# Batch-norm statistics aggregated in advance, layer norms by halves, and the attention of one sequence begun during the normalisation of the other

### Which function is being tuned?

```python
def _batchnorm(x, gamma, beta):                       # over all 16 * 512 rows
    return (x - mean(x, 0)) * rsqrt(var(x, 0) + EPS) * gamma + beta

x = _layernorm(x + L0(x))                             # eight Euler steps with adj
# L1, two batch norms
agg = einsum('nm,bmd->bnd', A_hat, x).reshape(-1, 128)
h = relu(_batchnorm(agg @ W1.T + b1, g1, be1))        # 256 columns
x = _layernorm(x + _batchnorm(h @ W2.T + b2, g2, be2))
# L2, causal attention
scores = where(causal, q @ k.T / sqrt(128) + adj, NEG)
x = _layernorm(x + softmax(scores) @ v @ Wo)
# L3: two graph products with adj, then four LSTMs over windows of 1 to 4 rows
x = _layernorm(x + L3(x, adj))
```

### What does the change do?

- Batch norm: when 7 and 13 sequences are counted, VectorE aggregates them into a mean and a variance, and scales the variance by the number of rows, so that with a count written once they stand as one more set of statistics. The last aggregate reads 4 sets (two halves in one set, and the last three sequences) in place of 16.
- Each of the two 128-column halves of the first norm has its own aggregate, power and fold. The fold has one step less behind the power.
- The products with W1 signal each half, and VectorE counts the last sequences in another order.
- Layer norms 2 and 3 go by halves: statistics, power and scaling for two of the four row blocks at a time; the halves of the second lie in two banks.
- In the attention, sequence 0's queries, scores and values come before sequence 1 is turned. ScalarE applies the second batch norm to sequence 1 (it was VectorE).
- The copies of the third layer's matrix (`Th`, `Tl`) are taken from the time between the W1 and W2 products to the attention. Filler products are cut in number and width.
- The third layer's input is rounded block by block, and TensorE takes each block as it comes.

```diff
+FOLDS = ((0, 7), (7, 13))
+LAST = 13
+        fin = sb("fin", [P, 3, 1 + B - LAST, 6])
...
# GpSimd
+            for f, (a, z) in enumerate(FOLDS):
+                pool.memset(fin[:, :, 0, 3 * f:3 * f + 1], float((z - a) * N)).then_inc(s["c_const"], 1)
...
-            pool.tensor_scalar(bve[:, 0:2], bmv[:, 0:2, 1], EPS, None, ALU.add).then_inc(s["bn_ve"], 1)
-            pool.tensor_tensor(brs[:, 0:2], bve[:, 0:2], mhalf[:, 0:2], ALU.pow).then_inc(s["bn_rs"], 1)
+            for h in range(HT):
+                batch_norm_scale(h)      # the same two operations on one column
...
# VectorE
-            for h in range(HT):
-                dve.bn_aggr(bmv[:, h, :], bst1[:, h, :, :].rearrange("p b k -> p (b k)")).then_inc(s["bn_ag"], 1)
+            def partial(columns, f, n):
+                a, z = FOLDS[f]
...
+                for c in columns:
+                    raw = bst1[:, c, a:z, :] if c < HT else bst2[:, a:z, :]
+                    dve.bn_aggr(fin[:, c, 0, 3 * f + 1:3 * f + 3], raw.rearrange("p b k -> p (b k)"))\
+                       .then_inc(s["bn_pre"], 1)
+                dve.wait_ge(s["bn_pre"], before + len(columns))
+                sums = fin[:, columns[0]:columns[-1] + 1, 0, 3 * f + 2]
+                dve.tensor_scalar(sums, sums, float((z - a) * N), None, ALU.mult).then_inc(s["bn_pre"], 1)
+            def whole(c, n):
...
+                dve.bn_aggr(bmv[:, c, :], fin[:, c, :, :].rearrange("p b k -> p (b k)")).then_inc(s["bn_ag"], 1)
...
             for h in range(HT):
+                minus_mean(h, b1c[:, h:h + 1])
+                fold(h, g1c[:, h:h + 1], be1c[:, h:h + 1])
-            for k in range(NT):
-                dve.wait_ge(s["t_cp"], k + 1)
-                sub(Th[:, k, :], Tl[:, k, :], adjT[:, k, :], "t_lo")
...
+            for b in range(OWN):
+                for half in range(2):
+                    at_ = slice(2 * half, 2 * half + 2)
+                    dve.wait_ge(s["a_t1"], 2 * b + half + 1)
+                    half_stats(second_half(b, half), stats[:, b, at_], mv[:, b, at_], 2 * b + half + 1)
+                for half in range(2):
+                    at_ = slice(2 * half, 2 * half + 2)
+                    dve.wait_ge(s["l_rs"], 2 * b + half + 1)
+                    normalised(rows4(x2s[:, b, :])[at_], second_half(b, half), mv[:, b, at_], rstd[:, b, at_],
+                               s["a_x2"])
...
# the masks; behind them, after the copies of the turned weights, the blocks 1 to 3
+                if b == 0:
+                    third_matrix_low(0)
...
# ScalarE
-            for k in range(NT):
-                copy(Th[:, k, :], adjT[:, k, :], "t_cp")
...
+            turned_second(0)
+            queries(0)
+            values(0)
+            turned_second(1)
+            exponents(0, 0, 1)
+            queries(1)
+            exponents(0, 1, NT)
+            exponents(1, 0, NT)
...
# TensorE
-            keep_clock(3)
+            keep_clock(1)
...
-            keep_clock(3)
-            turn_second(0).then_inc(s["a_t2"], 1)
-            turn_second(1).then_inc(s["a_t2"], 1)
-            queries(0)
-            queries(1)
+            keep_clock(2, P)
+            turn_second(0, 1)            # a filler of 128 columns behind each of its four turns
+            keep_clock(1, P)
+            queries(0)
+            values(0)
+            pe.wait_ge(s["a_qT"], 1)
+            scores(0, 0, 1)
+            turn_second(1, 0)
+            scores(0, 1, 3)
+            queries(1)
+            scores(0, 3, NT)
+            pe.wait_ge(s["a_qT"], 2)
+            scores(1, 0, NT)
+            turn_weights(0)
+            values(1)
+            turn_weights(1)
...
# TensorE, third layer
-                pe.wait_ge(s_hi, n)
                 for k in range(NT):
+                    pe.wait_ge(s_hi, blocks * (n - 1) + min(k + 1, blocks))
                     pe.matmul(dst, hi[:, k * P:(k + 1) * P], Th[:, k, :], start=(k == 0), stop=False)
```

More of the change, by code:

```diff
@@ L217, in build @@
         y2 = sb("y2", [P, OWN, N])
-        bst1 = sb("bst1", [P, HT, B, 6])
-        bst2 = sb("bst2", [P, B, 6])
+        bst1 = sb("bst1", [P, HT, LAST, 6])
+        bst2 = sb("bst2", [P, LAST, 6])
         bmv = sb("bmv", [P, 3, 2])
@@ L450, in _, with batch_norm_scale @@
                              s["ln_ag"], 4 * g + t + 1, s["ln_ve"], s["ln_rs"])
-            pool.wait_ge(s["bn_ag"], 2)
-            pool.tensor_scalar(bve[:, 0:2], bmv[:, 0:2, 1], EPS, None, ALU.add).then_inc(s["bn_ve"], 1)
-            pool.wait_ge(s["bn_ve"], 1)
-            pool.tensor_tensor(brs[:, 0:2], bve[:, 0:2], mhalf[:, 0:2], ALU.pow).then_inc(s["bn_rs"], 1)
+            def batch_norm_scale(c):
+                pool.wait_ge(s["bn_ag"], c + 1)
+                pool.tensor_scalar(bve[:, c:c + 1], bmv[:, c:c + 1, 1], EPS, None, ALU.add).then_inc(s["bn_ve"], 1)
+                pool.wait_ge(s["bn_ve"], c + 1)
+                pool.tensor_tensor(brs[:, c:c + 1], bve[:, c:c + 1], mhalf[:, 0:1], ALU.pow)\
+                    .then_inc(s["bn_rs"], 1)
+            for h in range(HT):
+                batch_norm_scale(h)
             pool.wait_ge(s["ld_adjm"], 16)
@@ L473, in _ @@
                 for b in range(OWN):
-                    inv_sqrt(out_v[:, b, :], (ve, ve2)[n][:, b, :], var[:, b, :, 1], EPS, s["l_ag"],
-                             OWN * n + b + 1, s["l_ve"], s["l_rs"])
+                    for half in range(2):
+                        at_ = slice(2 * half, 2 * half + 2)
+                        inv_sqrt(out_v[:, b, at_], (ve, ve2)[n][:, b, at_], var[:, b, at_, 1], EPS, s["l_ag"],
+                                 2 * (OWN * n + b) + half + 1, s["l_ve"], s["l_rs"])
             most = SKIPS - 1
@@ L667, in gcn @@
                 if live(b):
-                    act.wait_ge(s["n_w1"], b + 1)
+                    act.wait_ge(s["n_w1"], HT * (b + 1))
                     for h in range(HT):
-                        if b == B - 1 and h:
+                        if b == B - 1:
+                            act.wait_ge(s["n_st"], HT * b + h + 1)
+                        elif b == B - 2 and h:
                             act.wait_ge(s["n_st"], HT * b + 1)
@@ L689, in hidden @@
                 for h in range(HT):
+                    if t == 0:
+                        act.wait_ge(s["bn_sc"], 2 * (h + 1))
                     act.activation(r1[:, u, h, :], y1[:, h, bass.ds(t, 1), :].rearrange("p b n -> p (b n)"),
@@ L701, in _, with turned_second, queries, values @@
             act.activation(dscr[:, 0:1], mhalf[:, 0:1], ACT.Exp)
+            for k in range(2):
+                copy(Th[:, k, :], adjT[:, k, :], "t_cp")
             batch_norms_done(act)
[L704 to L707, removed]
+            act.activation(zs[:, 1, :], y2[:, 1, :], ACT.Identity, scale=bsc[:, 2:3], bias=bsh[:, 2:3])\
+               .then_inc(s["a_z1"], 1)
+            for k in range(2, NT):
+                copy(Th[:, k, :], adjT[:, k, :], "t_cp")
+            def turned_second(b):
+                for half in range(2):
+                    act.wait_ge(s["a_t2"], 2 * b + half + 1)
+                    copy(x2T[:, b, 2 * P * half:2 * P * (half + 1)], ps[:, 4 * b + 3 - half, 0:2 * P], "a_x2T")
+            def queries(b):
                 act.wait_ge(s["a_q"], b + 1)
                 copy(qT[:, b, :], ps[:, 4 * b, :], "a_qT")
-            for b in range(OWN):
-                for n, k in enumerate(ROWORDER):
+            def values(b):
+                act.wait_ge(s["a_v"], b + 1)
+                copy(vs[:, b, :], ps[:, 4 * b + 3, :], "a_vs")
+            def exponents(b, a, z):
+                for n, k in list(enumerate(ROWORDER))[a:z]:
                     bank, c = ROWPACK[k]
@@ L717, in _ @@
                                    accum_out=es[:, b, k:k + 1]).then_inc(s["a_p"], 1)
-            for b in range(OWN):
[L720 to L729, removed]
+            turned_second(0)
[6 more added lines that the diff above has]
+            exponents(1, 0, NT)
+            act.wait_ge(s["a_pt"], 1)
+            copy(pT[:, 0, 2, 0:256], ps[:, 2, 0:256], "a_pts")
+            values(1)
+            act.wait_ge(s["a_pt"], 2)
+            copy(pT[:, 1, 0, :], ps[:, 4, :], "a_pts")
+            copy(pT[:, 1, 2, 0:256], ps[:, 6, 0:256], "a_pts")
+            for b in range(OWN):
+                for k in range(NT):
+                    act.wait_ge(s["a_x3"], NT * b + k + 1)
+                    copy(x3h[:, b, k * P:(k + 1) * P], xn[:, k, b, :], "k_hi")
             for b in range(OWN):
@@ L786, in norm_stats @@
                 ins_.then_inc(s_ag, 1)
[L788 to L792, removed]
             dve.wait_ge(s["ld_w"], 16)
@@ L1131, in gcn @@
                 if live(b):
-                    for h in range(HT) if b < B - 1 else (1, 0):
-                        if b == B - 1 and h:
-                            dve.wait_ge(s["n_w1"], B)
+                    for h in range(HT) if b != B - 2 else (1, 0):
+                        if b == B - 1:
```

(169 more changed lines are left out.)

28 lines of the change are left out of this document (9 added, 19 removed).

### What does the profiler show before the change?

The page is one execution under the profiler, slowest core; times in us unless marked ns, Lnnn a source line. Parts: engine busy times, 40 slices in busy tenths (PEclk is TensorE's granted clock), DMA queues, the critical chain, the costliest instruction groups (busy, mean ns, idle before and its releaser), DMA issues.

```text
span 518.6 us, 6455 instructions; the slowest of 8 cores (516.3 to 518.6 us)
## 1 busy us (share of the span) xinstructions
PE 495.3 (96%) x2310; PEld 404.7 (78%) x2310; DVE 298.5 (58%) x789; ACT 220.6 (43%) x454; POOL 43.2 (8%) x74
## 2 busy tenths in 40 slices
PE   2799999999999999999999999999999999999995
PEld 1488999989889899898998987888874445766884
DVE  3969745445474444564545668766667355623565
ACT  3662222212142322352122514676658845246764
POOL 0400000000030000200001201100001001200004
PEclk9899999999999999999999999999999999999999
DMA  7301111201101101011000000014003000010001
GB/s 235 91 2 40 42 40 42 66 16 40 42 0 42 40 2 59 24 40 42 0 2 0 1 0 2 1 23 140 1 1 94 7 1 1 2 41 1 0 1 41
DMA packets 15536, 16.43 MB, mean 32 GB/s; under 512 B 1168, under 2 KB 11024, under 8 KB 15504
## 3 DMA queue, kind: packets, MB, share of 16 engines
q1 hardware_dynamic: 15504, 16.02, 10.3%
HBM read 14.97 MB, written 0.52 MB: 30 GB/s over the span
## 4 chain that ended last, share of the span: by engine, by line
PE 86%; DVE 6%; ACT 3%; DMA 1%; POOL 1%; issue 1%; POOLq 0%; SPq 0%; DVEq 0%
PE banks L1369 16%; PE banks L1368 16%; PE banks L1367 16%; PE banks L1470 6%; PE banks L1472 5%; PE banks L1471 5%; PE banks L1578 5%; PE banks L1710 5%; PE banks L1394 5%; ACT wide L755 2%; DMA Cb<-in_L_gnn_alpha_train 1%; PE banks L1618 1%; PE banks L1362 1%; PE banks L1735 1%; DVE Mn L824 1%
## 5 line engine op out<-in xcount | busy, mean ns | idle before, releaser
L1369 PE MATMUL banks<-Eh,Vl 128*128 128x384 f32 x192 | 64.3, 335 | 0.0
L1367 PE MATMUL banks<-Eh,Vh 128*128 128x384 f32 x192 | 64.3, 335 | 0.0
L1368 PE MATMUL banks<-El,Vh 128*128 128x384 f32 x192 | 64.2, 335 | 0.0
L1369 PE MATMUL banks<-Mh,xl 128*128 128x512 f32 x128 | 50.1, 391 | 0.0
L1367 PE MATMUL banks<-Mh,xh 128*128 128x512 f32 x128 | 50.1, 391 | 0.0
L1368 PE MATMUL banks<-Ml,xh 128*128 128x512 f32 x128 | 50.0, 391 | 0.0
L969 DVE TENSOR_TENSOR S<-banks,Cb 128x256 f32<-128x256 f32 x64 | 27.1, 423 | 37.4 <-PE banks L1369 37.4
L494 ACT ACTIVATE S2h<-S 128x512 fp32r<-128x512 f32 (+1 forms) x19 | 10.7, 565 | 80.5 <-DVE xn L971 80.5
L551 ACT ACTIVATE xn<-xn,znm,zrs 128x128 f32<-128x128 f32 x64 | 26.4, 483 | 34.5 <-DVE znm L944 34.5
L494 ACT ACTIVATE Vh<-banks 128x512 fp32r<-128x512 f32 x32 | 19.2, 599 | 45.5 <-PE banks L1369 45.5
L774 DVE TENSOR_TENSOR Vl<-banks,Vh 128x512 fp32r<-128x512 f32 x32 | 22.1, 691 | 27.8 <-ACT Vh L494 27.8
(11 more groups left out here) (242 smaller groups left out, 1068.3 us busy)
## 6 DMA issues: line engine op xcount, KB each, us to landing
xs<-in_x SPq DMA_DIRECT2D x16, 256.0 KB, 2.7
xsT<-in_xT SPq DMA_DIRECT2D x16, 256.0 KB, 3.0
LW<-in_lw SPq DMA_DIRECT2D x4, 512.0 KB, 7.5
adjT<-in_adjT SPq DMA_DIRECT2D x4, 256.0 KB, 7.6
adj_rows<-in_adj SPq DMA_DIRECT2D x4, 256.0 KB, 7.8
adjm<-in_adj SPq DMA_DIRECT2D x1, 1024.0 KB, 6.8
spare<-xn SPq DMA_DIRECT2D x16, 32.0 KB, 1.9
early<-in_later SPq DMA_DIRECT2D x1, 384.0 KB, 6.5
```

The costliest lines, as they stand in the source:

```text
L1367: pe.matmul(dst, lh, rh, start=(k == 0), stop=False)
L1368: pe.matmul(dst, lh, rl, start=False, stop=False)
L1369: mm = pe.matmul(dst, ll, rh, start=False, stop=(k == len(pairs) - 1))
```

### What were the times without the change?

| what | value |
|---|---|
| time, median of 3 | 520.2 us (519.76 to 526.94) |
| the profiled execution: its time, and span of its slowest core | 520.43 us, 518.6 us |
| PE, DVE, ACT, POOL busy in the span | 96%, 58%, 43%, 8% |
| granted TensorE clock, mean of each core | 0.995 to 0.998 |
| first graph layer to its last W1 products, 330.0 to 386.7 us | PE busy 56.65 us, DVE 35.51, clock 1.00 |
| up to the first W2 product, 386.7 to 393.8 us | PE busy 5.95 us, DVE 5.15, clock 1.00 |
| W2 products, 393.8 to 421.5 us | PE busy 27.69 us, ACT 25.11, clock 1.00 |
| second batch norm, 421.5 to 425.1 us | PE busy 2.59 us, DVE 2.49, clock 1.00 |
| second layer norm and attention, 425.1 to 445.0 us | PE busy 19.78 us, DVE 10.76, clock 1.00 |
| third layer norm, 445.0 to 456.0 us | PE busy 9.36 us, DVE 8.05, clock 1.00 |

### What happened to the run time?

Faster: a run takes 0.84% less time than it did.

The changed kernel takes 515.77 us (515.48 to 515.91), against 520.31 us for the kernel before on the same chip: a ratio of 0.9916, 95% interval 0.9904 to 0.9928, so it is faster by 4.5 us. The span of the slowest core falls from 518.6 to 514.1 us.

What follows compares the result with a forecast made beforehand. TensorE was taken to carry the 520.2 us, waiting in three gaps for normalisations through short VectorE and GpSimd steps. Savings of 2.2, 2.0 and 2.0 us sum to 6.2 us, giving 514.0 us; range 510.5 to 518.5.

Steps and rivals of the forecast that it cites:

- 514.0 us, 510.5 to 518.5, most likely within 2%: Whole kernel: 6.2 us saved; chances 0.22 faster by over 2%, 0.71 within 2%, 0.07 slower by over 2%.
- 2.2 us between the last W1 and the first W2 product: Between graph and hidden products: 24 values left to aggregate, first half column runs ahead during counting; 2.2 us saved.
- The partial aggregates land in the graph layer, where VectorE is free: Graph stage: VectorE is free for a third of the time there, so partial aggregates fit inside; no size given.
- the sum: Whole kernel: the savings of the three gaps add up to 6.2 us, giving 514.0 us.
- 2.0 us from the second batch norm to the end of the attention: Smaller aggregate, one fold step fewer, power of two blocks, earlier first-sequence scores; second sequence normalised later; 2.0 us saved.
- 2.0 us at the third norm: Second layer norm's 1.05 us power is split, last product chain takes blocks as they come; 2.0 us saved.
- The recurrent stage only starts earlier: Behind the three gaps: the recurrent stage merely starts earlier; no saving of its own is claimed.
- The other side, a lower clock with fewer fillers: TensorE, 425.1 to 445.0: some 14 us at the lower clock gives 528 us; slower by over 2%: chance 0.07.

### Why the prediction came out as it did

The main cause: three stretches in which TensorE waits for normalisations got shorter, by 2.2 us ahead of the W2 products (5.60 to 3.38 us), 1.1 us in the second norm and the attention (25.63 to 24.50 us) and 2.0 us at the third norm (11.06 to 9.05 us), together 5.3 us; and 1.2 us of it were lost in the graph layer (first W1 product to the end of the last, 60.3 to 61.5 us), whose products run about 2% longer because the new tile moved theirs to other addresses. With an unused tile that put those tiles exactly 512 bytes behind their old places the layer was back at 60.3 us and the kernel 5.6 us faster than before, at 514.04 us.

- *514.0 us, 510.5 to 518.5, most likely within 2%.* The time was 515.77 us, 0.84% faster. Direction and range held; the gain was put at 6.2 us and was 4.5 us. The terms below give 4.1 us of it; the start of the program, which differs by over 2 us from core to core, was about 0.5 us shorter on the slowest core.
- *2.2 us between the last W1 and the first W2 product, since the first half column runs ahead while the second is counted and the aggregates are short.* Measured 2.2 us. With all sets of statistics aggregated at the end, but the rest of the change kept, 1.8 us of it stayed, so aggregating in advance is the smaller part. That the size was hit is partly luck: some 0.7 us come from a step that the prediction did not count, the new order of counting, in which VectorE starts 0.09 us after the last but one sequence's W1 products and no longer waits for ScalarE's copy of 0.70 us.
- *The partial aggregates land in the graph layer, where VectorE is free.* That they cost nothing was right: with the tiles put 512 bytes behind their old places and the partial aggregates in it, the layer took 60.3 us as before. But the sum also took the layer to keep its length, and this step failed: it grew by 1.2 us on every core, by its tiles' addresses. Without any of the change's work, 32 bytes of padding in the kernel before gave 61.4 us as well, and 128 bytes gave 60.95 us.
- *2.0 us from the second batch norm to the end of the attention, of which only a part survives, since sequence 1 is normalised later.* This term was mis-sized: 1.1 us. Sequence 0's scores did come 2.2 us earlier, and sequence 1's last block was normalised 0.8 us later than before, as was said. But TensorE did not wait for that block. What the prediction left out is TensorE's own queue: from the first turn (transposition) of sequence 0's blocks to the attention's end it is busy nearly without a break. That turn came 1.9 us earlier, and the queue behind it grew from 17.18 to 17.95 us, of which 0.47 us are a wait for ScalarE's copy of sequence 1's queries. With the attention step by step the stretch took 25.21 us: 0.4 us come from fold and halves, up to 0.7 us from the order.
- *2.0 us at the third norm, by a split power and products that take blocks as they come.* Measured 2.0 us. The two waits of TensorE there, 0.50 and 1.14 us before, are gone: it is busy all of the 9.05 us, with the third layer's bias products ahead of the graph products. So 2.0 us is also all that there was to gain without shortening TensorE's own work. What each of the two steps gave alone, no run shows.
- *The recurrent stage only starts earlier.* From the first product with `wg0` to the end the kernel took 60.6 to 60.8 us in both.
- *The other side, a lower clock with fewer fillers.* The granted clock was 1.00 in each of the stretches after the change, and the case did not come up.

The aggregate's own times agree with a rule of the Trainium skill (page "VectorE: DVE Perf Modes", section "The TRN2 errata — SBUF-src ops pay a fixed extra latency per instruction"), by which an operation of VectorE that reads SBUF pays a fixed cost for each instruction, which weighs more the smaller the operand is: aggregating 96 values took 0.52 to 0.59 us and 24 values 0.27 us, a quarter of the values for half of the time.

### What carries over to other kernels?

Where a chain of small steps (count, aggregate, power, fold) stands between two stages, give one half of it to the next engine while the other half is counted, and let the counting start on what needs no copy by another engine: together this brought 1.8 us, and shortening the aggregate 0.4 us. An interleaved order gains only until the engine behind it is busy without a break: here TensorE got its first turn 1.9 us earlier, and from there on its own 17 us of work set the end. Look next for the waits that are left in that queue, here 0.47 us for one copy. And compare the untouched stages too: if every instruction of one is a little longer from its first period on, look at what moved in memory, and move the tiles with padding before anything else is blamed; here 512 bytes behind their old places gave the old length back.

### What did the hardware show that was not expected?

The pitch of TensorE's products depended on where their tiles start in a partition. The graph layer, with the same products and a granted clock of 1.00, took, by the shift of its tiles against the kernel before:

| shift, bytes | kernel | graph layer, us |
|---|---|---|
| 0 | before | 60.28 to 60.34 |
| 32 | before, padded | 61.36 to 61.42 |
| 96 | changed | 61.48 to 61.51 |
| 128 | changed, padded | 60.94 to 60.97 |
| 128 | before, padded | 60.93 to 60.99 |
| 288 | changed, aggregates at the end | 61.35 to 61.42 |
| 512 | changed, padded | 60.29 to 60.34 |

At 128 bytes the twelve graph products were nearly as short as before (2.73 against 2.72 us) and the six W1 products were not (1.40 against 1.36 us). Not every stage cares: the Euler products of the first layer, from the first with `Eh` and `Vh` to the first graph product, took 265.3 to 265.4 us in all these kernels, though in some their tiles were moved as well, by 288 bytes in the changed kernel. The W1 weights themselves (`w1h`, `w1l`) lie ahead of all the new tiles and were never moved, so it is not their place that lengthens the W1 products. Which of the other tiles matters, and whether it is TensorE's own reads that take longer or a meeting with the reads and writes of VectorE and ScalarE, is open. The Trainium skill (page "SBUF — State Buffer", section "SBUF: two separate sides") says that on the engines' side TensorE waits for nobody; no run here stilled the other engines, so these runs neither bear that out nor contradict it.
